# Three blocks of a Macaron layer merged into one interleaved program, with the token shift and q with k made by transposes

## The edit

The three blocks become one program: each engine runs a generator for each block, and a common order (a block's "from" plus its plan's time) says whose stage is next. x stays in SBUF, at fixed addresses, and buffers of one block lie where those of another have been read; waits on the earlier block's last readers guard them. The token shift before the projections is made by writing the transposes one column further; that before the feed-forward stays a DMA. q and k of a head stand side by side and share one transpose. The local mask is a bf16 matmul into the rough scores' bank. The last 42 columns of both halves of w1 share one product. The first four pieces of weights are asked for ahead of the mask tables and the other tiles of x, the fourth into a room of its own. All offsets and turns of the plan are new, and a few filler matmuls ("extra") are added.

```diff
@@ the program @@
-        stored = [ctx.enter_context(nc.semaphore(f"stored{n}")) for n in range(T // P - EDGE + 1)]
-        local_block(nc, "ffn1", c, x_cur, ffn, a["rope_local"], [(0, 0)] * depth, SCHEDULES["ffn1"],
-                    x_0=a["L0_attn_x"], prelude=constants)
-        attention_block(nc, "attn", c, a["L0_attn_x"], x_cur, x_res, attn, a["rope_attn"],
-                        {name: a[name] for name in ("rough_mask", "pad_T", "pad_bias")}, SCHEDULES["attn"])
-        local_block(nc, "ffn2", c, x_cur, ffn, a["rope_local"], [(EDGE - 1, EDGE)] + [(EDGE, EDGE)] * (depth - 1),
-                    SCHEDULES["ffn2"], x_res=x_res, result=out, stored=stored)
+        ffn1 = local_block(nc, "ffn1", c, of_ffn, chains, x_tile, x_rest, ffn, a["rope_local"], [(0, 0)] * depth,
+                           SCHEDULES["ffn1"], x_0=a["L0_attn_x"], prelude=constants)
+        attn1 = attention_block(nc, "attn", c, of_attn, chains, x_tile, x_rest, a["L0_attn_x"], attn, a["rope_attn"],
+                                {name: a[name] for name in ("rough_mask", "pad_T", "pad_bias")}, SCHEDULES["attn"], ffn1)
+        ffn2 = local_block(nc, "ffn2", c, of_ffn, chains, x_tile, x_rest, ffn, a["rope_local"],
+                           [(EDGE - 1, EDGE)] + [(EDGE, EDGE)] * (depth - 1), SCHEDULES["ffn2"], result=out, after=attn1)
+        parts = {"ffn1": ffn1, "attn": attn1, "ffn2": ffn2}
+        def in_turn(programs):
+            for _, _, name in sorted((SCHEDULES[name]["from"] + time * SCHEDULES[name]["pace"], n, name)
+                                     for name, part in parts.items() for n, (time, _) in enumerate(part.timed)):
+                next(programs[name])
+            for program in programs.values():
+                for _ in program:
+                    assert False
...
+            @block.tensor
+            def _(eng):
+                in_turn({name: part.tensor(eng) for name, part in parts.items()})
...
@@ filler @@
+def keep_running(eng, c, bank, times):
+    for _ in range(times):
+        eng.matmul(bank[:, 0:2 * P], c["ident_bf"][:, :], c["band_bf"][:, :], start=True, stop=True)
@@ waits between blocks @@
+            def wait_for_room(engine):
+                if after:
+                    engine.wait_ge(*after.early_read)
+                    engine.wait_ge(*after.v_copied)
+            def wait_for_rest(engine, seen):
+                if after and not seen:
+                    seen.append(True)
+                    engine.wait_ge(*after.ended)
-                moves = layer_of(n) + (x_0 is not None)
-                if moves:
-                    engine.wait_ge(x_moved[slot(n)], shifts(n) * moves)
-                else:
-                    engine.wait_ge(x_in[slot(n)], 32)
+                if layer_of(n):
+                    was = place[number[layer_of(n) - 1, tile_of(n)]]
+                    engine.wait_ge(work.freed(("z", *was)), work.turn(("z", *was)))
+                elif second:
+                    engine.wait_ge(*after.x_ready[tile_of(n) // 2])
+                else:
+                    engine.wait_ge(normalised.semaphore, normalised.value(n))
@@ weights @@
-                        if at == SLOTS:
-                            load_scales()
-                            if x_0 is None:
-                                for tile in of_layer_0[FT:]:
-                                    load_x(tile)
+                    if at == ALONE + 1:
+                        load_scales()
+                        for m in waiting:
+                            load_x(m)
+                    if stage == "WD":
+                        held = piece_before(n)
+                        if held is not None:
+                            sp.wait_ge(piece_split, splits + held + 1)
+                        load_piece(n)
+                        if n == ALONE and prelude:
+                            prelude.load(sp)
@@ local block, TensorE @@
+                    band = c["band_edge_bf" if is_edge(i) else "band_bf"]
+                    for m, h in enumerate(pair(hp)):
+                        eng.matmul(bank[:, m, P if starts(i) else 0:2 * P], c["ident_bf"][:, :],
+                                   band[:, P if starts(i) else 0:2 * P], start=True, stop=False)
...
-                            last = eng.matmul(out, qA[:, h, i % RQ, :], keys, start=True, stop=True)
+                        last = eng.matmul(out, qA[:, h, i % RQ, :], keys, start=False, stop=True)
-                            for x in "ga":
-                                off, n, _ = chunk(x, m)
-                                bank = work.fill(eng, (x, f, m))
-                                product(bank[0:n, 0:width], [(w1_hi[:, k, off:off + n], w1_lo[:, k, off:off + n],
-                                                           hnT_hi[:, k, 0:width], hnT_lo[:, k, 0:width])
-                                                          for k in range(KD)]).then_inc(work_ready, 1)
+                        for x in "ga" if m < HF else "a":
+                            off = chunk(x, m)[0] if m < HF else HF * P
+                            bank = work.fill(eng, (x, f, m))
+                            product(bank[:, 0:width], [(w1_hi[:, k, off:off + P], w1_lo[:, k, off:off + P],
+                                                        hnT_hi[:, k, 0:width], hnT_lo[:, k, 0:width])
+                                                       for k in range(KD)]).then_inc(work_ready, 1)
-                            transposes((stage, n), [x_tok[:, slot(n), 0:P], x_shift[:, slot(n), :]])
+                        before = x_kept[:, :] if is_edge(n) else c["band"][:, P:2 * P] if tile_of(n) == 0 \
+                            else x_tile[:, tile_of(n) - 1, P:D]
+                        bank = work.fill(eng, (stage, n))
+                        for at, src in ((1, before), (0, x_tok[:, slot(n), 0:P]), (P + 1, x_tok[:, slot(n), P:D])):
+                            last = eng.transpose(bank[:, at:at + P], src, c["ident"][:, :])
+                        last.then_inc(work_ready, 1)
-                            for g in normed(n):
-                                eng.wait_ge(qk_done.semaphore, qk_done.value((n, g)))
-                                for half in range(2):
-                                    transposes(("qk"[g], n, half), [
-                                        qk_twice[:, g, h, :, :].rearrange("p a d -> p (a d)")
-                                        for h in range(half * HP, (half + 1) * HP)])
+                        for g in normed(n):
+                            eng.wait_ge(qk_done.semaphore, qk_done.value((n, g)))
+                        for half in range(2):
+                            transposes(("qk", n, half), [qk_tok[:, h, :, :].rearrange("p a d -> p (a d)")
+                                                         for h in range(half * HP, (half + 1) * HP)])
@@ local block, ScalarE @@
+                    if use[0] == "q":
+                        eng.activation(qA[0:HD, heads_of(use[2]), use[1] % RQ, :], bank_view(use, n), ACT.Copy)
@@ local block, VectorE @@
+                            if dve_adds(n):
+                                eng.wait_ge(work.freed(use), work.turn(use))
+                                eng.tensor_tensor(by_cos[:, g, :], by_cos[:, g, :], by_sin[:, g, :],
+                                                  ALU.add).then_inc(rope_sem, 1)
-                            band = c["band_edge" if is_edge(n) else "band"]
-                            for m, h in enumerate(pair(hp)):
-                                rough = s_ps[:, m, keys]
-                                last = eng.tensor_tensor_reduce(rough, rough, band[:, keys], 1.0, MASKED, ALU.add,
-                                                                ALU.max, top[:, n % 2, h:h + 1])
+                        h, h2 = pair(hp)
+                        last = eng.tensor_reduce(top[:, n % 2, h:h2 + 1:h2 - h], s_ps[:, :, keys], AX_X, ALU.max)
@@ local block, GpSimd @@
-                            for g in normed(n):
-                                eng.tensor_tensor(qk_twice[:, g],
-                                                  by_cos[:, g, :].rearrange("p (h a d) -> p h a d", a=1, d=HD)
-                                                  .to_broadcast([P, H, 2, HD]),
-                                                  inv[:, n % 2, g * H:(g + 1) * H].rearrange("p (h a d) -> p h a d", a=1, d=1)
-                                                  .to_broadcast([P, H, 2, HD]), ALU.mult).then_inc(qk_sem, 1)
+                            eng.tensor_tensor(qk_tok[:, :, 1 - g, :], by_cos[:, g, :].rearrange("p (h d) -> p h d", d=HD),
+                                              inv[:, n % 2, mine].rearrange("p (h a) -> p h a", a=1)
+                                              .to_broadcast([P, H, HD]), ALU.mult).then_inc(qk_sem, 1)
@@ attention: key stages read x in SBUF @@
```

(152 more changed lines are left out.)

2384 lines of the change are left out of this document (1236 added, 1148 removed), and 29 rows, old and new, of the table SCHEDULES.

## The program it belongs to

```python
def _L0_ffn_ref(x, ...):                    # 2 layers of:
    h = shift_token(x)                      # second half of the columns comes from the token before
    q, k, v = split(h @ wqkv)               # 8 heads of 64
    q, k = rotary_xpos(l2norm(q) * qs, l2norm(k) * ksc)
    o = local_attention(q, k, v)            # windows of 128, each sees the window before
    x = x + o @ wo
    h = layernorm(shift_token(x)) * lg + lb
    a, g = split(h @ w1 + b1)               # 682 columns each
    x = x + (a * gelu(g)) @ w2 + b2
def reference(x, ...):
    x = x + 0.5 * _L0_ffn_ref(_layernorm(x), ...)
    x = x + _L0_attn_ref(_layernorm(x), ...)   # causal attention, 16 heads of 16
    x = x + 0.5 * _L0_ffn_ref(_layernorm(x), ...)
    return x
```

## The kernel as it stood

| what | value |
|---|---|
| median of 3 runs | 1203.09 us (1199.73 to 1234.26) |
| the profiled execution's own time | 1198.95 us |
| its span on the slowest core (core 6) | 1197.1 us |
| spans of the 8 cores | 1185.9 to 1197.1 us |
| PE, PEld busy | 894.5 us (75%), 744.9 us (62%) |
| DVE, ACT, POOL busy | 674.0 us (56%), 506.6 us (42%), 461.1 us (39%) |
| mean granted TensorE clock, core 6 | 0.870 of full speed |

### Its profile

The page is one execution under the profiler, slowest core; times in us unless marked ns, Lnnn a source line. Parts: engine busy times, 40 slices in busy tenths (PEclk is TensorE's granted clock), DMA queues, the critical chain, the costliest instruction groups (busy, mean ns, idle before and its releaser), DMA issues. The chain is left out here.

```text
span 1197.1 us, 17215 instructions; the slowest of 8 cores (1185.9 to 1197.1 us)
## 1 busy us (share of the span) xinstructions
PE 894.5 (75%) x6022; PEld 744.9 (62%) x6022; DVE 674.0 (56%) x1888; ACT 506.6 (42%) x912; POOL 461.1 (39%) x529
## 2 busy tenths in 40 slices
PE   1469988879889998605588999952569876878896
PEld 1357877878778787504455555531457776766785
DVE  4747866655667644227787774132466634657442
ACT  2334553525446443101444766721244542434541
POOL 1766654646555411143320100002565305646221
PEclk9768998999999999656779999975769989788998
DMA  6400001000110000050000000015010110001000
GB/s 139 116 8 14 11 8 54 8 12 10 40 40 10 13 12 14 10 164 1 1 1 1 1 2 10 10 54 139 1 47 12 54 53 15 26 5 37 5 20 28
DMA packets 56596, 36.08 MB, mean 30 GB/s; under 512 B 31043, under 2 KB 51904, under 8 KB 56512
## 3 DMA queue, kind: packets, MB, share of 16 engines
q1 hardware_dynamic: 56512, 34.99, 10.9%
HBM read 28.62 MB, written 3.28 MB: 27 GB/s over the span
## 5 line engine op out<-in xcount | busy, mean ns | idle before, releaser
L1143 POOL TENSOR_TENSOR ffn_room<-ffn_room 128x512 f32<-128x512 f32 x53 | 67.7, 1277 | 133.9 <-DVE ffn_room L1012 133.9
L1180 POOL TENSOR_TENSOR ffn_actT_lo<-ffn_act,ffn_actT_hi 128x256 fp32r<-128x256 f32 (+1 forms) x84 | 57.5, 694 | 142.1 <-ACT ffn_actT_hi L922 141.2
L636 PE MATMUL ffn_work_ps<-ffn_hnT_hi,ffn_w_hi 128*128 128x256 f32 (+1 forms) x336 | 97.9, 292 | 10.4 <-issue 9.5
L1156 POOL TENSOR_TENSOR ffn_qk_twice<-ffn_room,ffn_inv 128x1024 f32<-128x1024 f32 x53 | 103.4, 1972 | 2.1
L644 PE MATMUL ffn_work_ps<-ident,ffn_qk_twice 128*128 128x128 f32 x424 | 73.9, 339 | 40.3 <-POOL ffn_qk_twice L1156 39.5
L1853 DVE CUSTOM_DVE_ANT_0 attn_s_ps<-attn_s_ps,attn_rough_mask 128x512 f32<-128x512 f32 (+3 forms) x160 | 91.2, 627 | 17.7 <-PE attn_s_ps L1537 17.6
L637 PE MATMUL ffn_work_ps<-ffn_hnT_lo,ffn_w_hi 128*128 128x256 f32 (+1 forms) x336 | 96.4, 288 | 0.0
L638 PE MATMUL ffn_work_ps<-ffn_hnT_hi,ffn_w_lo 128*128 128x256 f32 (+1 forms) x336 | 95.6, 285 | 0.0
L644 PEld LDWEIGHTS ffn_work_ps<-ident,ffn_qk_twice 128*128 128x128 f32 x424 | 62.4, 176 | 48.1 <-POOL ffn_qk_twice L1156 46.4
L875 ACT ACTIVATE ffn_probs<-ffn_st_ps 128x512 f32<-128x512 f32 (+1 forms) x108 | 59.3, 558 | 75.6 <-PE ffn_st_ps L690 73.4
L636 PE MATMUL ffn_work_ps<-ffn_wqkv_hi,ffn_hT_hi 128*128 128x512 f32 x160 | 73.1, 457 | 18.5 <-DVE ffn_hT_lo L939 15.8
(11 more groups left out here) (205 smaller groups left out, 2681.4 us busy)
## 6 DMA issues: line engine op xcount, KB each, us to landing
ffn_staged<-in_L_ffn_wqkv SPq DMA_DIRECT2D x16, 384.0 KB, 5.3
ffn_staged<-in_L_ffn_w SPq DMA_DIRECT2D x16, 341.0 KB, 3.3
ffn_rot<-in_rope_local SPq DMA_DIRECT2D x27, 128.0 KB, 4.0
ffn_x_shift<-ffn_x_tok SPq DMA_DIRECT2D x47, 63.5 KB
ffn_staged<-in_L_ffn_wo SPq DMA_DIRECT2D x8, 256.0 KB, 4.0
ffn_staged<-in_L_ffn_w SPq DMA_DIRECT2D x4, 384.0 KB, 4.4
ffn_x_tok<-in_L_attn_x SPq DMA_DIRECT2D x8, 128.0 KB, 3.8
ffn_staged<-in_L_ffn_w SPq DMA_DIRECT2D x4, 256.0 KB, 3.9
```

The source lines that it names most:

```text
L636: eng.matmul(out, ahi, bhi, start=(k == 0), stop=False)
L1156: eng.tensor_tensor(qk_twice[:, g], by_cos[:, g, :].rearrange("p (h a d) -> p h a d", a=1, d=HD) .to_broadcast([P, H, 2, HD]), inv[:, n % ...
```

## Timing with the edit

Change in run time: -7.9%.

The changed kernel takes 1105.13 us (median of 8 runs, 1102.49 to 1107.45), the kernel before 1199.78 us in the same comparison. The ratio is 0.921, 95% interval 0.9195 to 0.923: about 94 us less. In some executions the cores of one die show a lower granted clock and take some per cent longer; ratios given with an interval leave these out.

A forecast was written before the change was run, and what follows sets the result against it. The prediction took TensorE to bound the dense stretches, with the gain mostly where it idles at block transitions. 1203 - 40 - 25 - 40 = 1098, lowered to 1092 us for uncounted gaps; range 1045 to 1135.

The forecast's parts named there:

- First transition: End of first local block and attention's start, 500 to 600 us: 47 us less at the dense share, taken as 40 us.
- dense busy share of 0.84: TensorE busy 168.9 of 200 us from 300 to 500 us; the forecast applied this share to matmuls at both transitions.
- Second transition: Start of second local block, 800 to 870 us: 41 us less at 0.84 busy, taken as 25 us.
- Inside the blocks and at the start: Halved q/k transposes and GpSimd multiplication, cheaper maxima, vanished shift transfers, earlier weights, against added mask matmuls and copies: 40 us gained.
- The way to end slower: An attention instruction waiting for data holds an engine before ready local work: about 1240 us; slower by over 2% 0.03.
- the 6 us allowed for gaps filled elsewhere: Overlap may also fill gaps not counted in the sum, so 1092 us was forecast instead of 1098.

## Review

### Why the forecast of about 1092 us was near, and which of its terms were not

The change took 94 us off (1199.8 to 1105.1 us). The main cause is that the ends and starts of the three blocks leave TensorE less idle: from 500 to 600 us it is busy for 76.6 instead of 44.6 us. With both transitions put back in serial order inside the one program, the ratio to the kernel before rose from 0.921 to 0.9555, 41 us of 1200. With, besides, every transfer, weight split and setting of constants held until the earlier block's last result, it rose to 0.982, another 32 us. The intervals are 34 to 48 us and 24 to 40 us. By the stretches between fixed points of the traces (the first block's last sum, the attention's first and last rough score, the second block's first score) the two are 48 and 21 us. The sum is firm, 73 or 69 us; how it divides is known only to some 10 us. The last 22 us of the 94 are what the changes inside the blocks, the dropped barriers and the dropped way through DRAM give together.

**First transition: forecast 40 us, measured 38 us.** The forecast took 47 us of idle TensorE as the bound, by packing its work of 500 to 600 us at a dense busy share of 0.84, and 40 as the likely part. The attention's first rough score came 47 us earlier (581.9 to 534.6 us, medians of the cores), of which some 9 us were gained inside the first block. But the mechanism has two halves that the forecast did not part. In serial order the first rough score comes at about 562.5 us; overlap brings another 28 us. It shortens the stretch after the block's end by 50 us and delays that end by 22 us. The early transfers and weight splits bring 11 us (the stretch takes 77.4 us without them, 66.3 us with them). Without either, that stretch is as long as in the kernel before (76.7 us), so the dropped barrier and the dropped way through DRAM show no gain here.

**The dense share was too high for the mixed stretch.** From 500 to 600 us TensorE is busy 76.6 us, not 84. From 520 to 560 us VectorE is the busier one, 31.8 us of 40 against TensorE's 27.6. The longest waits of TensorE that the trace shows from 480 to 600 us are for VectorE (13.1 us for the low part of the attention's input, 8.2 us for its rotary sums). The forecast looked at TensorE alone. With the share measured there, 0.77, its own sum would give 42 us as an estimate instead of 47, so the cut to 40 covered a cause that it did not name, which is partly luck. The forecast also kept TensorE's 44.6 us of busy time as they were; its granted clock in these 100 us rose from 0.61 to 0.83, and no run shows what that alone is worth.

**Second transition: forecast 25 us, measured 36 us.** This term was too small. The stretch from the attention's last rough score to the second block's first score fell from 132.2 to 96.0 us. Overlap gave 20 us of it (116.4 us in serial order), work done ahead 10 us (126.2 us without it), and 6 us remain even then. The forecast cut the bound of 41 us to 25 because the second block needs the attention's last sums, and named nothing for the rotary tables and weights that are in place when the sums come. With their transfers held back GpSimd waited 18.8 us for the rotary table, 9.3 us in plain serial order, and ScalarE 10.4 us for the weights.

**Inside the blocks and at the start: forecast 40 us, measured about 17.** This is the step that failed. With both transitions serial and nothing done ahead, the first block ended 9 us earlier than before (496.5 against 505.6 us, its start included), and the last stretch took 8 us less (326.4 against 334.3 us). GpSimd's product of q and k did fall from 103.4 to 57.0 us and the transposes of q and k from 73.9 to 36.5 us, and TensorE's wait for that product from 39.5 to 22.8 us. VectorE's plain maximum is cheaper too, as forecast, and by more than its row of 68.9 us lets see, since reading out the masked maxima stood in a group of its own (29.1 us): putting them back gave VectorE 15.9 us more of busy time. But ScalarE's busy time rose from 506.6 to 549.6 us, and TensorE's fell by only 11.3 us in all. Taking the mask matmuls out again and masking on VectorE changed nothing that can be measured (ratio 0.924 against 0.921, intervals overlap): TensorE was busy for 11.1 us less and waited 8.8 us longer for VectorE's maximum (39.9 against 31.1 us). The scores go back and forth between the two engines through one bank, and what one saves the other waits for. Why the rest of this term came out small stays open: the last columns of w1 that share one product, the shift by transposes and the halved transposes were not tried apart.

**The start gained 4 us, not more.** The first local scores come at 47 us instead of 51 us (medians of the cores). On the slowest core TensorE waited 17.6 us for the shifted x before; now it starts after 13.9 us, when x is normalised. But its first projection starts at 27.9 us instead of 24.8 us (24.5 instead of 24.7 us in the median of the cores), after 13.1 us of waiting for the low part of its operand. VectorE, which writes that, waits 8.9 us at an instruction that needs the transfer of the next tile of x, and its own splits of the weights, whose high parts ScalarE had finished by 11.7 us, come behind it:

```profile
22.74 0.43 DVE L1129 BATCH_NORM_STATS2 ffn_x_bn<-x_tile 128x6 f32<-128x256 f32 x1 [8.86 <-DMA x_tile<-in_L_attn_x]
...
23.30 2.66 DVE L1139 TENSOR_TENSOR ffn_wqkv_lo<-ffn_staged,ffn_wqkv_hi 128x768 fp32r<-128x768 f32 x3
25.88 1.21 DVE L1139 TENSOR_TENSOR ffn_wqkv_lo<-ffn_room,ffn_wqkv_hi 128x768 fp32r<-128x768 f32 x1
...
27.34 0.41 DVE L1100 TENSOR_TENSOR ffn_hT_lo<-ffn_work_ps,ffn_hT_hi 128x256 fp32r<-128x256 f32 x1
```

The change had put the other tiles of x behind the weights, so the shift's removed transfer was followed by the wait for another one. An order with the splits ahead of that instruction was not tried.

**The way to end slower did not happen.** The forecast's fear was that ready work of a local block stands behind an attention instruction that waits, up to 1240 us in all. The first block's last sum came 22 us later than in serial order; how much of that is such standing behind, and how much the plain sharing of the engines, no run parts. One case is in the trace at the end of this document: a local sum of VectorE starts at 480.58 us, behind an attention scaling that was held for 7 us. The 22 us stayed far below the 50 us that the overlap saved after them.

So the total, 94 us against 111 forecast (1203 to 1092), came out near partly by luck: the second transition's term was 11 us too small, that for the inside of the blocks 23 us too large, and the 6 us allowed for gaps filled elsewhere have no counterpart in the stretches.

### What to carry to other kernels

Before merging stages of two programs, cut the span at marks that both versions share and read each transition's idle time from there; then part it into what early transfers and constants can fill and what only overlapped work can fill. Here the first was 32 us and the second 41 us by the runs' ratios (21 and 48 us by the stretches in the traces). Take the busy share of the engine that the incoming stage uses most, not that of the engine that bounds the rest. Look in each engine's order for an instruction that waits for a transfer while ready work stands behind it: at the start that took back what the removed transfer had given. Moving work between two engines that hand one buffer back and forth may bring nothing, in either direction.

### What the runs showed of the hardware

A single GpSimd memset held VectorE for 7 us. Timeline of the changed kernel around it (start, duration, engine, line; "x2" are two instructions shown as one):

```profile
471.70 1.80 POOL L2177 MEMSET attn_v<- 128x2048 f32 x1 [3.77 <-PE ffn_work_ps L767]
...
472.12 8.54 DVE L2028 TENSOR_SCALAR attn_h_tok<-x_rest,attn_mv_l,attn_rstd_l 128x256 f32<-128x256 f32 x2 [1.65 <-PE attn_work_ps L1743]
473.45 7.07 POOL L2178 MEMSET attn_qT<- 128x8192 f32 x1
...
480.58 0.41 DVE L1205 TENSOR_TENSOR x_tile<-ffn_work_ps,x_tile 128x256 f32<-128x256 f32 x1
...
481.84 0.55 PE L1735 MATMUL attn_work_ps<-attn_wqk_hi,attn_hT_hi 128*128 128x256 f32 x1 [9.55 <-DVE attn_hT_lo L2062]
```

The second of two VectorE scalings takes 7.09 us and ends at 480.66 us, 0.14 us after the memset; in the serial orders the median of these scalings is 0.41 us. TensorE then has waited 9.55 us. Three other cores of the same run show the same two durations. The serial runs show it too, with a longest scaling of 8.66 us across two memsets in a row (1.80 and 6.92 us). In the kernel before the same memset ran from 513.6 to 520.6 us, while VectorE's sum with two operands took its usual 0.69 us at 514.65 us. The Trainium skill ("SBUF — State Buffer", section "Who interferes with whom") states that a VectorE instruction in a two-port mode (a tensor_scalar can enter one) and a GpSimd instruction exclude each other for the whole instruction, and that one with two operands in SBUF is held only by a GpSimd instruction that reads SBUF. Both agree with the traces: the scaling was held through the 7.07 us of memset, the sum of two operands was not. That the scaling ran in such a mode itself, no run shows. The time that another place for the memset would give was not tried.
